# A two-layer attention and channel-mixing kernel: one masked product spreads the key maxima, the queries' softmax works on 160 columns, last-token copies become a masked sum, and the first key weights come in two loads

### Which function is being tuned?

```python
def cross(q, k, v):                       # first residual: 128 queries over 2048 context rows
    qh, kh, vh = heads(q @ Wq + bq), heads(k @ Wk + bk), heads(v @ Wv + bv)
    attn = softmax(qh @ kh.T / sqrt(32))
    return merge(attn @ vh) @ Wo + bo

def per_token(x):                         # second residual: within each token, over its 16 heads
    Q, K, V = (x @ W.T for W in (W_Q, W_K, W_V))      # each reshaped to (B, L, H=16, hd=32)
    sK = softmax(swapaxes(K, -1, -2), axis=-1)        # over the 16 heads, for each feature
    tran_V = einsum('bldh,blhe->blde', sK, V)
    return einsum('blhd,blde->blhe', softmax(Q, axis=-1), tran_V)   # Q: over the 32 features

def channel_mix(x):                       # third residual
    xr, xk = mix(x, x_prev, mu_r), mix(x, x_prev, mu_k)
    return sigmoid(xr @ W_r.T) * (relu(xk @ W_k.T) ** 2 @ W_v.T)

x = x + cross(layernorm(x), ctx, ctx)
x = x + per_token(layernorm(x))
x = x + channel_mix(layernorm(x))
```

### Which lines change?

- The key weights of a half come in two loads of 256 KB (feature columns 0 to 255 and 256 to 511) in place of one of 512 KB, and `absorbed` waits for each. The first logits tile does its high and low context products for features 0 to 255 and then for the rest.
- The key maxima over 4 tiles are multiplied by a mask that puts each partition group in columns of its own (`km_own`, 4 x 33 columns), and one product with the group matrix spreads them, in place of four products with selecting matrices. This product stands ahead of the last quarter of the query projection; the maximum over the groups is taken before the queries' sums.
- The queries' softmax has 4 x 32 columns for 32 tokens and 32 columns for the 33rd token of all four tiles (160), in place of 4 x 64 (256), with two exponentials. ScalarE does the exponential of the keys first.
- Of the four products that lay queries out by rows, GpSimd does one and VectorE three. The four `g` products go to four banks and are masked one by one, in place of two by two.
- The 33rd token's output comes by a masked product and a sum on VectorE, in place of four small copies on two engines.
- The constants lose four matrices, and two head outputs change places with the last weighted products.

```diff
             def key_weights(h, part):
+                sp.dma_start(wkt_sb[:, h, part, :, :], wkt[h, part]).then_inc(in_wkt[2 * h + part], 16)
...
             query_weights(1)
-            key_weights(0)
+            key_weights(0, 0)
+            key_weights(0, 1)
...
             def absorbed(h):
-                pe.wait_ge(in_wkt[h], 16)
...
                 for kt in range(KT):
+                    if kt % 2 == 0:
+                        pe.wait_ge(in_wkt[2 * h + kt // 2], 16)
...
             def logits(h, t):
+                for ins in ((0, 1), (2, 3)) if h == t == 0 else (range(KT),):
+                    if t == 0:
+                        pe.wait_ge(S["qp_hi_set"], 2 * h + (2 if ins[-1] == KT - 1 else 1))
+                    for kt in ins:
+                        pe.matmul(o, ct_hi[:, t, kt, :], qp_hi[:, kt, c], start=kt == 0, stop=False)
+                    if h == 0 and t in part_of:
+                        pe.wait_ge(S["ct_lo_set"], part_of[t])
+                    for kt in ins:
+                        pe.matmul(o, ct_lo[:, t, kt, :], qp_hi[:, kt, c], start=False, stop=False)
...
-                    if dt:
-                        head_output(1, dt - 1)
+                    if dt == KT - 2:
+                        head_output(1, 0)
+                        head_output(1, 1)
+                head_output(1, KT - 2)
                 head_output(1, KT - 1)
...
-            project_parts(2, "w_q", cen_parts).then_inc(S["proj_q"], 1)
-
+            project_parts(2, "w_q", cen_parts, range(KT - 1))
             pe.wait_ge(S["km_set"], 1)
-            for j in range(HPT):
-                last = pe.matmul(ps[:, 5, j * TP:(j + 1) * TP], const[:, C_SPREAD + j, :], km[:, 0, :], start=True, stop=True)
-            last.then_inc(S["spread_mm"], 1)
+            pe.matmul(ps[:, 5, 0:HPT * TQ], const[:, C_GROUP, :], km_own[:, :, :].rearrange("p j t -> p (j t)"),
+                      start=True, stop=True).then_inc(S["spread_mm"], 1)
+            project_parts(2, "w_q", cen_parts, range(KT - 1, KT)).then_inc(S["proj_q"], 1)
...
             for g in range(NG):
-                last = pe.matmul(ps[:, 2 + g // 2, g % 2 * GW:(g % 2 + 1) * GW], k_flat[:, g * P:(g + 1) * P],
-                                 q_flat[:, g * GW:(g + 1) * GW], start=True, stop=True)
-                if g % 2:
-                    last.then_inc(S["g_mm"], 1)
+                pe.matmul(ps[:, G_BANKS[g], 0:GW], k_flat[:, g * P:(g + 1) * P], q_flat[:, g * GW:(g + 1) * GW],
+                          start=True, stop=True).then_inc(S["g_mm"], 1)
...
             laid_under(2)
+            act.wait_ge(S["ek_sub"], 2)
+            act.activation(ek[:, :, :], ek[:, :, :], ACT.Exp).then_inc(S["ek_exp"], 1)
+            act.wait_ge(S["eq_sub"], 1)
+            act.activation(q_tr[:, 0:KT, :], q_tr[:, 0:KT, :], ACT.Exp, scale=rstd_col[:, 0:1]).then_inc(S["eq_exp"], 1)
+            act.activation(q_tr[:, TAIL, :], q_tr[:, TAIL, :], ACT.Exp, scale=rstd_row[:, TQ - 1:TQ]).then_inc(S["eq_exp"], 1)
...
-            for b in range(TB // HD):
-                o = q_tr[:, :, b * HD:(b + 1) * HD]
-                act.activation(o, o, ACT.Exp, scale=rstd_col[:, b * HD:b * HD + 1]).then_inc(S["eq_exp"], 1)
-            act.wait_ge(S["ek_sub"], 2)
-            act.activation(ek[:, :, :], ek[:, :, :], ACT.Exp).then_inc(S["ek_exp"], 1)
...
-            act.wait_ge(S["h_mm"], 2)
-            for j in range(HPT // 2, HPT):
-                o = slice(HD * j, HD * (j + 1))
-                act.activation(x2[o, :, TQ - 1], ps[o, 6, j * KT:(j + 1) * KT], ACT.Copy).then_inc(S["x2_act"], 1)
...
-            dve.tensor_reduce(km[:, 0, 0:TQ], k_sum[:, :, :].rearrange("p m t -> p t m"), AX_X, ALU.max).then_inc(S["km_set"], 1)
+            link(dve.tensor_reduce(km[:, 0, :], k_sum[:, :, :].rearrange("p m t -> p t m"), AX_X, ALU.max))
+            dve.tensor_tensor(km_own[:, :, :], tiles_over(km[:, 0, :], HPT), over(head_of[:, :], TQ), ALU.mult).then_inc(S["km_set"], 1)
             dve.wait_ge(S["std_set"], 2)
-            link(dve.reciprocal(rstd_row[:, 0:TQ], std[:, 2, :]))
-            link(dve.transpose(rstd_col[:, :], rstd_row[:, :]))
+            link(dve.reciprocal(rstd_row[:, :], std[:, 2, :]))
+            dve.transpose(rstd_col[:, :], rstd_row[:, 0:HD])
+            dve.wait_ge(S["spread_mm"], 1)
+            dve.tensor_reduce(km[:, 1, :], ps[:, 5, 0:HPT * TQ].rearrange("p (j t) -> p t j", j=HPT), AX_X, ALU.max).then_inc(S["k_top"], 1)
             dve.wait_ge(S["proj_q"], 1)
-            link(dve.tensor_reduce(q_sum[:, :, 0:TQ], sum_of_parts(2), AX_X, ALU.add))
-            q_turned = mark(dve.transpose(q_tr[:, :, :], q_sum[:, :, :]))
-            dve.wait_ge(S["spread_mm"], 1)
-            dve.tensor_reduce(km[:, 1, 0:TQ], ps[:, 5, 0:HPT * TP].rearrange("p (j t) -> p t j", j=HPT)[:, 0:TQ, :],
-                              AX_X, ALU.max).then_inc(S["k_top"], 1)
+            dve.tensor_reduce(q_sum[:, 0:KT, :], sum_of_parts(2)[:, :, 0:HD, :], AX_X, ALU.add)
+            link(dve.tensor_reduce(q_sum[:, TAIL, 0:KT], sum_of_parts(2)[:, :, TQ - 1, :], AX_X, ALU.add))
+            link(dve.transpose(q_tr[:, :, :], q_sum[:, :, :]))
+            link(dve.tensor_reduce(q_mx[:, :], q_tr[:, :, :], AX_X, ALU.max))
+            dve.tensor_tensor(q_tr[:, :, :], q_tr[:, :, :], over(q_mx[:, :], HD), ALU.subtract).then_inc(S["eq_sub"], 1)
             dve.wait_ge(S["ksum_mm"], 1)
             dve.wait_ge(S["ek_sub"], 1)
+            link(dve.tensor_reduce(km[:, 1, :], over_tiles(7), AX_X, ALU.add))
+            dve.reciprocal(r_k[:, :], km[:, 1, :]).then_inc(S["r_k_set"], 1)
+            dve.wait_ge(S["eq_exp"], 2)
+            link(dve.tensor_reduce(q_mx[:, :], q_tr[:, :, :], AX_X, ALU.add))
+            link(dve.reciprocal(q_over[:, :], q_mx[:, :]))
+            link(dve.tensor_tensor(q_tr[:, :, :], q_tr[:, :, :], over(q_over[:, :], HD), ALU.mult))
+            dve.transpose(eq[:, 0:KT, 0:HD], q_tr[:, 0:KT, :]).then_inc(S["eq_set"], 1)
+            dve.transpose(eq[:, :, TQ - 1], q_tr[:, TAIL, :]).then_inc(S["eq_set"], 1)
...
-            for j in range(HPT):
+            for j in range(HPT - 1):
                 o = slice(HD * j, HD * (j + 1))
+                dve.tensor_tensor(q_t[0:HD, :, j * KT:(j + 1) * KT], eq[o, 0:KT, :].rearrange("p m t -> p t m"), over(r_k[o, :], KT),
                                   ALU.mult).then_inc(S["q_rows"], 1)
-            for i in range(NG // 2):
-                dve.wait_ge(S["g_mm"], i + 1)
...
+            for g in range(NG):
+                dve.wait_ge(S["g_mm"], g + 1)
+                dve.tensor_tensor(g_m[:, g, :].rearrange("p (t h) -> p t h", h=H), ps[:, G_BANKS[g], 0:GW].rearrange("p (t h) -> p t h", h=H),
+                                  const[:, C_MASK, :].rearrange("p (t h) -> p t h", h=H), ALU.mult).then_inc(S["g_set"], 1)
...
             dve.wait_ge(S["h_mm"], 2)
-            for j in range(HPT // 2):
-                o = slice(HD * j, HD * (j + 1))
-                dve.tensor_copy(x2[o, :, TQ - 1], ps[o, 6, j * KT:(j + 1) * KT]).then_inc(S["x2_set"], 1)
+            link(dve.tensor_tensor(last_own[:, :, :], ps[:, 6, 0:H].rearrange("p (j m) -> p j m", j=HPT), over(head_of[:, :], KT), ALU.mult))
+            dve.tensor_reduce(x2[:, :, TQ - 1], last_own[:, :, :].rearrange("p j m -> p m j"), AX_X, ALU.add).then_inc(S["x2_set"], 1)
...
+            pool.wait_ge(S["r_k_set"], 2)
+            pool.wait_ge(S["eq_set"], 2)
+            o = slice(HD * (HPT - 1), HD * HPT)
+            pool.tensor_tensor(q_t[0:HD, :, (HPT - 1) * KT:HPT * KT], eq[o, 0:KT, :].rearrange("p m t -> p t m"),
+                               over(r_k[o, :], KT), ALU.mult).then_inc(S["q_last"], 1)
```

More of the change, by code:

```diff
@@ L45 @@
 TP = 96
-TB = 64
 TG = P // H
 NG = TQ // TG
+G_BANKS = (2, 3, 7, 0)
 GW = TG * H
@@ L64 @@
 PARTS = 3
-C_ID, C_SPREAD, C_GROUP, C_MASK = 0, 1, 1 + HPT, 2 + HPT
+C_ID, C_GROUP, C_MASK = range(3)
+TAIL = KT
 TAIL_WEIGHTS = ("w_q", "w_k", "wv", "wo", "w_v")
@@ L122, in perceiver @@
         mix = place("mix", [P, 2, KT, 2])
-        const = place("const", [P, 3 + HPT, P])
+        ek = place("ek", [P, KT, TQ])
+        km = place("km", [P, 2, TQ])
+        km_own = place("km_own", [P, HPT, TQ])
+        head_of = place("head_of", [P, HPT])
+        const = place("const", [P, 3, P])
         assert at[0] <= nc.sbuf_top, (at[0], nc.sbuf_top)
@@ L140, in perceiver @@
         wq_sb = place("wq_sb", [P, KT, KT, P])
-        wkt_sb = place("wkt_sb", [P, KT, D])
+        wkt_sb = place("wkt_sb", [P, HALVES, 2, MPH, D // 2])
         at[0] = ct_at
@@ L164, in perceiver @@
         q_raw = place("q_raw", [P, KT, TQ])
-        head_of = place("head_of", [P, HPT])
         std0 = place("std0", [P, 4, TQ])
@@ L187, in perceiver @@
         share = place("share", [P, TQ])
+        last_own = place("last_own", [P, HPT, KT])
         under = place("under", [P, PARTS, NG * TG, HPT, KT], BF16)
@@ L202, in perceiver @@
         same = place("same", [P, P], BF16)
```

(96 more changed lines are left out.)

### Where does the old version spend its time?

The page is one execution under the profiler, slowest core; times in us unless marked ns, Lnnn a source line. Parts: engine busy times, 40 slices in busy tenths (PEclk is TensorE's granted clock), DMA queues, the critical chain, the costliest instruction groups (busy, mean ns, idle before and its releaser), DMA issues.

```text
span 149.2 us, 3103 instructions; the slowest of 8 cores (147.5 to 149.2 us)
## 1 busy us (share of the span) xinstructions
PE 141.1 (95%) x1274; PEld 137.4 (92%) x1275; DVE 116.5 (78%) x216; ACT 85.9 (58%) x146; POOL 15.7 (10%) x35
## 2 busy tenths in 40 slices
PE   7959999999999999999999999999999979899892
PEld 7849999999999999999999999999999879876891
DVE  0437284989599999798499999999979749777873
ACT  3139345967597478731676684517481448865710
POOL 4200000000000000050000011099100100200000
PEclk9999999999999999999999999999999999999999
DMA  4989999999200000009999800160607000000000
GB/s 91 204 252 359 306 334 323 334 345 327 92 2 4 0 0 0 4 0 275 248 310 283 362 2 4 18 264 0 281 4 277 4 2 4 0 4 0 0 4 18
DMA packets 4189, 19.93 MB, mean 134 GB/s; under 512 B 720, under 2 KB 848, under 8 KB 2256
## 3 DMA queue, kind: packets, MB, share of 16 engines
q1 hardware_dynamic: 4176, 19.74, 41.8%
HBM read 19.68 MB, written 0.07 MB: 132 GB/s over the span
## 4 chain that ended last, share of the span: by engine, by line
PE 85%; DMA 6%; DVE 3%; ACT 2%; issue 2%; SPq 1%; DVEq 0%
PE ps L406 11%; PE ps L410 10%; PE ps L414 10%; PE ps L444 10%; PE ps L450 10%; PE ps L445 10%; DMA wkt_sb<-in_wkt 6%; PE ps L334 4%; PE ps L346 3%; PE ps L382 3%; PE ps L488 3%; PE ps L525 2%; PE ps L358 1%; PE ps L534 1%; PE ps L653 1%
## 5 line engine op out<-in xcount | busy, mean ns | idle before, releaser
L444 PE MATMUL ps<-p_hi,cr_hi 128*128 128x264 f32 x120 | 30.9, 289 | 0.0
L445 PE MATMUL ps<-p_hi,cr_lo 128*128 128x264 f32 x120 | 30.4, 284 | 0.0
L445 PEld LDWEIGHTS ps<-p_hi,cr_lo 128*128 128x128 f32 x120 | 22.7, 189 | 0.0
L444 PEld LDWEIGHTS ps<-p_hi,cr_hi 128*128 128x128 f32 x120 | 22.6, 189 | 0.0
L406 PE MATMUL ps<-qp_hi,ct_hi 128*128 128x264 f32 x128 | 21.7, 290 | 0.0
L410 PE MATMUL ps<-qp_hi,ct_lo 128*128 128x264 f32 x128 | 20.8, 284 | 0.0
L414 PE MATMUL ps<-qp_lo,ct_hi 128*128 128x264 f32 x128 | 20.8, 284 | 0.0
L715 ACT ACTIVATE sc<-ps 128x264 f32<-128x264 f32 x32 | 12.4, 389 | 13.0 <-PE ps L414 12.0
L450 PE MATMUL ps<-p_lo,cr_hi 128*128 128x264 f32 x120 | 19.5, 285 | 0.0
L406 PEld LDWEIGHTS ps<-qp_hi,ct_hi 128*128 128x128 f32 x128 | 17.8, 188 | 0.3 <-ACT qp_hi L709 0.2
L410 PEld LDWEIGHTS ps<-qp_hi,ct_lo 128*128 128x128 f32 x128 | 17.7, 188 | 0.0
(11 more groups left out here) (213 smaller groups left out, 241.7 us busy)
## 6 DMA issues: line engine op xcount, KB each, us to landing
cr_raw<-in_ctx_r SPq DMA_DIRECT2D x4, 1024.0 KB, 26.1
ct_raw<-in_ctx_t SPq DMA_DIRECT2D x3, 1024.0 KB, 16.3
wq_sb<-in_wq SPq DMA_DIRECT2D x4, 256.0 KB, 7.4
wkt_sb<-in_wkt SPq DMA_DIRECT2D x2, 512.0 KB, 10.6
w_q_sb<-in_w_q SPq DMA_DIRECT2D x1, 1024.0 KB, 7.1
w_k_sb<-in_w_k SPq DMA_DIRECT2D x1, 1024.0 KB, 11.2
wv_sb<-in_wv SPq DMA_DIRECT2D x1, 1024.0 KB, 14.0
wo_sb<-in_wo SPq DMA_DIRECT2D x1, 1024.0 KB, 16.2
```

Source lines behind the costliest of these rows:

```text
L444: pe.matmul(o, cr_hi[:, t, d], hi, start=t == 0, stop=False)
L445: pe.matmul(o, cr_lo[:, t, d], hi, start=False, stop=False)
```

### How fast was the old version?

| what | value |
|---|---|
| median of 3 runs | 150.25 us (150.06 to 150.59) |
| profiled execution, its own time | 150.97 us |
| span of its slowest core (core 4) | 149.2 us (cores 147.5 to 149.2) |
| TensorE busy | 141.1 us, 95% |
| VectorE busy | 116.5 us, 78% |
| ScalarE busy | 85.9 us, 58% |
| GpSimd busy | 15.7 us, 10% |
| chain that ended last | TensorE 85%, DMA 6%, VectorE 3%, ScalarE 2%, issue 2% |

### What was predicted before the run?

The prediction took TensorE as the limit in the long middle. From 150.25 us before, gains of 0.4 at the start, 0.7 in the second layer and 0.1 at the attention's end, 1.2 us in all, gave 149.1 us, range 148.3 to 149.9.

### Faster or slower?

Faster: a run takes 0.51% less time than it did.

The kernel after took 149.93 us (median of 20 runs, 148.90 to 150.79) against 150.59 us of the kernel before in the same rounds (20 runs, 150.06 to 152.17). The ratio is 0.9949, with a 95% interval from 0.9927 to 0.9972: faster by 0.77 us, between 0.42 and 1.10. The time itself lies 0.03 us over the end of the forecast range (148.3 to 149.9 us); the kernel before took 0.34 us more in these rounds than the 150.25 us that the forecast started from.

What follows compares the result with a forecast made beforehand.

Steps and rivals of the forecast that it cites:

- The last token: End of the attention: two small copies leave the chain and two short operations come, 0.1 us gained.
- the start: First logits: half the products, about 1.0 us, run while the second key-weight load comes; 0.6 us at most, 0.4 counted.
- The middle term: Second layer: key exponential, value projection and queries' row layout move forward by about 0.7 us.
- The early maxima: Second layer: one spreading product, 0.3 us for four's 1.11, brings the maximum about 1 us earlier, later steps about 0.7.
- The masking ahead of the reciprocal: Second layer: one more masking, by estimate 0.3 us, stands against the gain.
- The strongest way to the other side: Added issue delays context loads by 0.43 us, maskings eat the second layer's gain: about 150.7 us; slower given 0.07.

### Why was the prediction right in direction, and where its steps missed?

**The main cause.** The kernel is faster because the second layer's chain is 1.17 us shorter on every core: 24.45 to 24.49 us from the first key projection to the last addition before, 23.27 to 23.29 after. The kernel after without the 160 columns, with the row layout on VectorE alone, the masking two by two and the whole loads of before, takes it apart. Spreading the key maxima early, with the key exponential first, is worth 0.41 us (11.12 to 10.71 us up to the first product of keys and queries). The softmax over 160 columns, with one of four row blocks on GpSimd, brings 0.31 us on top of that (10.71 to 10.40). The last token's sum in place of four small copies is worth 0.38 us (3.86 to 3.48 us from there to the third layer's centring). The remaining 0.06 us go, by difference, to masking the products one by one. With the key weights loaded whole as before and all else changed, the ratio was 0.9937 [0.9902, 0.9971]; with the whole change it was 0.9949 [0.9927, 0.9972]. The split loads are not what makes the gain. The exchange of two head outputs was not run alone; from the first logits to the first key projection the cores take 109.9 to 110.6 us on average in the four executions with it and 110.2 to 110.5 in the four without, so no gain clear of the scatter shows there.

**The sum came out near, by terms that missed.** The forecast was 1.2 us faster, from 0.4 us at the start, 0.7 us up to the products and 0.1 us at the end of the attention. Measured by the ratio it was 0.77 us, with 1.10 at the edge of the interval. The middle term was 0.72 us. The last was 0.45 us, and for the first no trace shows a gain.

**The step that failed: the start.** The forecast let half of the products with the first key weights run while the second load was coming, and counted 0.4 us. The term was read from one core, the slowest of one execution, which had waited 1.80 us for the first key weights. The other seven cores of that execution waited between nothing and 1.6 us. Over four profiled executions with whole loads, 32 cores, the first key projection starts at 121.39 us on average (median 121.28); over three with split loads, 24 cores, at 121.35 us (median 121.18). (The run without the 160 columns is left out, since one of its cores started 4 us late.) The wait itself is gone: with split loads no core shows it, and the first logits start earlier by about 0.3 us on average (10.97 against 11.25 us). But TensorE then meets its next waits; in the kernel with the split loads alone, five of the eight cores waited 0.2 to 0.3 us for the low part of a context tile, and four waited 0.3 to 0.5 us for ScalarE's copy of the logits. The split loads alone gave 0.9969 [0.9938, 0.9999]; that leaves room for the forecast 0.4 us, but what the traces show is near nothing, 0.05 us beside a scatter of more than 1 us.

**The early maxima: time right, path wrong.** The maximum was forecast about 1 us earlier, and was: 5.4 us after the first key projection before (122.72 to 128.16), 4.4 us after (120.97 to 125.35). The forecast had the value projection and the queries' row layout both come 0.7 us earlier, with the value projection on the chain. That projection ended 1.1 us earlier (9.5 to 8.4 us after the first key projection), but the chain left it: in the kernel after, the copies of its result start at 129.76 us, 0.4 us after it has ended, when ScalarE is free of the key rows. The path now goes through the queries' sum, transpose, maximum and subtraction (125.49 to 127.24 us), ScalarE's exponentials and its eight row copies. That fits the narrower softmax being worth 0.22 us alone (11.12 to 10.90) and 0.31 us behind the early maxima. The 0.7 us were right only as the sum of both parts.

**The masking ahead of the reciprocal cost nothing of itself.** It takes the 0.30 us that were estimated, but ends before TensorE is through with three quarters of the query projection (124.62 us). What the chain does pay is the spreading product, which lies ahead of the last quarter: 0.40 us at 124.62, where a quarter of the old 1.11 us, 0.3 us, was forecast. It has 132 columns where each of the four had 96. The queries' sum starts 4.5 us after the first key projection, against 4.2 before.

**The last token was mis-sized.** 0.1 us was forecast, since the two new short operations were set against the copies they replace. They run on VectorE from 134.26 to 134.63 us, beside ScalarE's three copies of the other tokens, which end at 134.65. So they cost the chain nothing, and both of ScalarE's small copies leave it: 0.38 us. A copy of 32 x 4 elements had taken 0.17 us and one of 32 x 128 takes 0.27, so the small ones are nearly all fixed cost. The Trainium skill, "VectorE: DVE Perf Modes", section "The TRN2 errata — SBUF-src ops pay a fixed extra latency per instruction", gives ScalarE 172 cycles plus one per element from PSUM at 1.2 GHz; by estimate that is 0.15 and 0.25 us, and the traces agree to 0.03 us.

**Between 1.17 and 0.77 us.** The interval of the ratio ends at 1.10 us, so a part of the second layer's gain seems not to have arrived in the time, which is that of the slowest core. The mean core fares better: over the runs compared, its span fell by 0.95 us in the kernel after with the key weights loaded whole and by 1.28 us in the one with a single store of the output, the slowest core's by 0.79 and 0.99 us. The landing of the output is where the two profiled executions differ: from the last addition to the end 2.0 us on every core before, 2.0 to 3.5 us after, 2.67 on average. It is not a price of the change that could be shown. The kernel before with 288 more packets, whose compute is unchanged, landed its output 2.0 to 3.0 us after the last addition and took the time of before (0.9994 [0.9963, 1.0026]); with the 160 columns alone two cores took 2.8 and 3.1 us; with whole loads the stretch was there as well, and with one store in place of two it was there with up to 3.9 us. On average over the cores the landing is 2.4 to 2.7 us in the four profiled executions whose last additions end at 144.3 to 145.5 us, and 2.0 to 2.5 us in the four where they end at 145.6 to 146.2; one execution of each kernel is too few to call the early end a cause. What decides it from execution to execution stays open, and so does how often the kernel before pays it.

**The strongest way to the other side**, a delay of the context loads by the added issue and new maskings that eat the gain, did not occur: the issue of both parts took 0.91 us in place of 0.43, and the first logits did not start later. The four single maskings take VectorE 0.96 us against 0.87 for the two before, and the stretch that holds them is no longer for it.

### What carries over to other kernels?

A wait that the slowest core shows in one execution is one draw: before a term is taken from it, it should be looked for on all cores, since a step that stands on transfers may scatter by more than the change is worth, while a chain of engines taking turns can be summed (here the starts scatter by 1.7 us over the cores of one execution, and the second layer's chain by 0.04). When one branch of two that join is shortened, the chain goes over to the other, so two changes on both branches are worth more together than apart (0.72 us against 0.41 and 0.22 here). Small operations at the end of a chain that follow larger ones on the same engine are worth their full time when they can be moved beside them on an engine that is idle (0.38 us here).

### What did the runs show of the hardware that was not expected?

The landing of a 33 KB store is not of one length. The same wait of the issuing queue was 1.2 us on some cores and 2.6 us on others of one execution, although the bytes had gone out. The transfers of core 6 of the kernel after, between 142 and 148 us (40 slices of 0.15 us):

```profile
GB/s 109 0 0 0 0 0 0 0 0 0 0 0 0 0 0 0 0 0 143 83 0 104 120 2 0 0 0 0 0 0 0 0 0 0 0 0 0 0 0 0
```

The last bytes move in the slice that ends at 145.6 us; the queue's wait of 2.6 us, which began at 144.7, ends at 147.3. So 1.7 us pass with no bytes of this core moving. On core 4 of the execution before the last bytes move at 148.4 us and the wait ends at 148.8. The Trainium skill, "DMA: Bandwidth & Descriptors", section "Latency and other measured facts", puts the time to HBM at 0.2 us on average and 2 us under high load, and calls the receipt round trip to the target memory the main part of a transfer's fixed cost. The 0.4 and 1.7 us here lie within that, but no run here shows which load it would be.
